# Stacking copies of the mixing matrices and activations issued by SyncE, a second accumulator for tile 1's convolution, and a reordered start in a two-layer conditioned FFN on eight cores

## The chip, the cores and the metric

The kernel runs as one program on 8 cores of one Trainium2 chip. Each core takes 8 of the 64 batches and computes them alone. The time is the device time in microseconds of the slowest core, as a median over runs. Engines: TensorE (PE), VectorE (DVE), ScalarE (ACT), GpSimd (POOL) and SyncE (SP), each with its own program in order; they meet through semaphores.

## The reference

Per batch x is 64 channels by 1024 columns. Cut to what matters:

```
c0  = grouped_conv1d(x, weight, K=9, groups=4) + (cond @ c_weight.T) + bias
x1  = x + c0 @ W0.T + b0 + 2 * sum_{top-2 experts} p_e * (c0 @ A_e.T) @ B_e
att = softmax(mlp(cond))                       # 8 kernels, gelu MLP of two layers
mix = einsum(att, weight_k); bias = att @ bias_k
c1  = mix @ x1 + bias                          # per batch a 64x64 matrix over channels
out = x1 + c1 @ W1.T + b1 + 2 * sum_e w_e * (c1 @ A_e.T) @ B_e   # thresholded gate
```

## The kernel before

A tile is two batches, 128 rows; a core has four. The program has eight steps n: 0 to 3 are layer 0 of tiles 0 to 3, 4 to 7 layer 1. Every fp32 operand is split into an fp16 high part and an fp16 rest, and a product is three matmuls: high x high, high x low, low x high (SPLITS).

A step is: fill the PSUM tile `mix` (layer 0: `conv`, 48 matmuls; layer 1: `mix_channels`, 32), `lift` it on DVE to `act` with the bias added, copy the high part on ACT (`high`, tile ah), subtract on DVE (`input_low`, tile al), then for each of 8 chunks k the gate columns into `gat[n % 2]` and the 1024 base columns into `acc[n % 2]`. DVE makes the expert weights (`gate0`, `weigh` to hw), PE transposes them (`turn`), ACT and DVE split them (`expert_high` to hwh, `expert_low` to hwl), and PE adds the experts. `add_x` adds the sum to res.

The weights come in pieces: a DMA by SP into one of six stage buffers, `split_high(p)` on ACT, `split_low(p)` on DVE. In the first steps PE follows a list written out by hand of triples `first(n, k, i)`: one product i of chunk k of tile n, one narrow and two wide matmuls, each waiting only for the piece's part that it reads. So tiles 0 and 1 are worked on side by side while weights arrive. The order on every engine is the order in which the code is written.

The band matrices of the convolution are made by PE (`spread_band`) and copied to SBUF: the high ones from acc[0] by ACT, the low ones from gat[0] and gat[1] by DVE (`band_low`). `split_x(t, e)` makes high and low parts of the convolution's input: the low part on DVE for tile 0 and on POOL for tile 1. `context` sums the conditioning into PSUM and ctxb; POOL computes its low operand cprodl.

In layer 1 two batches share the 128 rows, and their high and low parts are stacked for PE with small DMAs from SBUF to SBUF: `stack_x1(t)` copies x1h and x1l of tile t into x1s, `stack_mixed` copies halves of aggh and aggl (the mixing matrices, computed by `mixed_kernels` on DVE during n = 2, split by ACT and DVE during n = 3). POOL issues these and the two bias additions, `bias0(t)` and `bias1(t)`, DMAs of 512 KB that add a broadcast row to res. `mixed_bias` on PE (L1041) sums the mixed bias from wbs, whose low part DVE writes in `bias_low` (L750).

Of the kernel before, what the change touches and what calls it, by code (L numbers as in the profile page):

```python
# [7 lines left out]
ALU = mybir.AluOpType  # L8
# [4 lines left out]
P = 128  # L13
# [52 lines left out]
def adaln_ffn(nc, x, x_conv, cond_t, conv_w, w_l0, lora_b0, b_l0, mlp_w, mlp_b2, kern, bias_k,  # L66
# [5 lines left out]
    with ExitStack() as ctx:  # L72
# [134 lines left out]
        s_band_l = sem("s_band_l")  # L207
# [50 lines left out]


# [13 lines left out]
        def _(sp):  # L273
# [46 lines left out]
        def _(pool):  # L320
# [68 lines left out]
            def stack_x1(t):  # L389

                for part, there in enumerate((s_x1h, s_x1l)):
                    pool.wait_ge(there, t + 1)
                    for e in range(2):
                        pool.dma_start(x1s[batch_rows((e + part) % 2), t, e, :], (x1h, x1l)[part][batch_rows(e), :])\  # L394
                            .then_inc(s_x1s[t], 16)

            def stack_mixed():

                for tab, there in ((aggh, s_aggh), (aggl, s_aggl)):
                    for e in range(2):  # L400
                        pool.wait_ge(there, e + 1)
                        pool.dma_start(tab[batch_rows(1 - e), e, :, :], tab[batch_rows(e), e, :, :])\
                            .then_inc(s_aggs, 16)

            def bias1(t):
                stack_x1(t)
                pool.dma_start(res[:, t, :], b_l1.partition_broadcast(P), accum_op=ALU.add).then_inc(s_x1b[t], 16)
# [4 lines left out]
            for t in range(2, TILES):  # L412
                bias1(t - 2)
                if t == 2:
                    stack_mixed()
                bias0(t)
            for t in range(2, TILES):
                bias1(t)

        @block.scalar  # L420
        def _(act):
# [90 lines left out]

            act.dma_start(pair[CG:2 * CG, :, :], conv_w[:, PH - 1:PH - 1 + SPAN, :]).then_inc(s_pair[1], 16)
# [4 lines left out]
            context_high()  # L518
            split_x(0, 1)
# [19 lines left out]
            high(2)  # L539
            expert_high(1)  # L540
            split_high(shared_extra[0])
# [28 lines left out]
        def _(dve):  # L570
# [16 lines left out]
            def lift(n, halves=(0, 1)):  # L587
# [9 lines left out]
                for h in halves:  # L597
                    dve.wait_ge(s_fill, 2 * n + h + 1)
                    part = mix[:, h * HALF:(h + 1) * HALF]
# [182 lines left out]
            def band_low(b):  # L782
                dve.wait_ge(s_band_mm, 2 + b + 1)
                nc.vector.tensor_copy(band[:, 1, PH * b:PH * (b + 1), :],
                                      gat[b][:, :].rearrange("p (q o) -> p q o", q=PH)).then_inc(s_band_l, 1)
# [6 lines left out]
            def context():  # L792
# [4 lines left out]
                    out=ctxb[:, :, :], in0=acc[1][:, 0:NB * CH].rearrange("p (b o) -> p b o", b=NB), scalar=S_CONV,  # L797
# [7 lines left out]
            band_low(0)  # L805
            band_low(1)
# [6 lines left out]
            lift(1, (0,))  # L813
            split_low(0)
            lift(1, (1,))
            split_low(1)
            input_low(1, (0,))
            split_low(2)
            input_low(1, (1,))
            split_low(3)  # L820
# [4 lines left out]
            split_x(2, 0)  # L825
            split_x(2, 1)
            attention_logits()
            expert_low(0)
# [3 lines left out]
            lift(2)  # L832
            input_low(2)
            expert_low(1)
# [46 lines left out]
        def _(pe):  # L881
# [55 lines left out]
            def conv(n, halves=(0, 1)):  # L937

                for e in halves:
                    if n:  # L940
                        pe.wait_ge(s_lift, 2 * (n - 1) + e + 1)
                    for i, (a, b) in enumerate(SPLITS):
# [8 lines left out]
                        for win in range(2):  # L951
                            if n == 0:
                                pe.wait_ge((s_band_h, s_band_l)[b], win + 1)
# [232 lines left out]
```

## Time and profile before

| | |
|---|---|
| median of 3 runs | 135.36 us (135.11 to 135.78) |
| the profiled execution, its own time | 135.68 us |
| span of its slowest core (core 7) | 133.9 us, so 1.8 us lie around it |
| spans of all cores | 132.4 to 133.9 us |
| PE busy on core 7 | 129.0 us, 96% of the span |
| DVE, ACT, POOL busy | 91.2, 50.6, 36.5 us |
| granted TensorE clock | 0.999 to 1.000 on all cores |
| first chunk matmul on PE | 14.68 us, the first of five triples before 17.55 |
| x1l copies of tiles 1, 2 and 3 issued by POOL | 71.15, 82.20 and 95.92 us |
| first output issued by SP | 90.57 us |

Busy time is a share of the whole span; a timeline row gives the start and the length of one instruction or of a merged group (x2), and in brackets the idle time of the engine before it with what ended it. Wide matmuls are pipelined: a matmul of 512 columns is shown 0.38 us long, but the next one starts 0.22 us after it.

### The profile page before, as it was taken

The numbers are of one execution on the slowest core, as the hardware profiler recorded it, in microseconds if no ns is written. First come the engines' busy times: TensorE is split into PE (matmuls) and PEld (weight loads), VectorE is DVE, ScalarE is ACT, GpSimd is POOL, SyncE is SP. The second block draws the span as 40 slices with busy tenths as digits, with TensorE's granted clock in tenths as the row PEclk, the third lists the DMA queues.
The fourth block names the chain that finished last, engine by engine and source line by source line (L and its number), as shares of the span: only waits on it lengthen the run. The fifth ranks groups of instructions, "written<-read, shape, count | busy, mean of one in ns | idle before, by whom it ended". The sixth has DMA issues, their size and how long they took to land.

```text
span 133.9 us, 2571 instructions; the slowest of 8 cores (132.4 to 133.9 us)
## 1 busy us (share of the span) xinstructions
PE 129.0 (96%) x1013; PEld 74.2 (55%) x1013; DVE 91.2 (68%) x183; ACT 50.6 (38%) x85; POOL 36.5 (27%) x61
## 2 busy tenths in 40 slices
PE   6989999999999999999999999999999999999993
PEld 1458645556484647646445457456554646464562
DVE  3288999775897989998997598656580647045031
ACT  3447786994218625031943911304040104000000
POOL 6337988600020023005755054100620000000000
PEclk9999999999999999999999999999999999999999
DMA  3999999999999999813798868644374400022022
GB/s 61 192 293 305 295 325 321 316 336 315 330 320 300 277 328 268 212 43 70 209 202 217 155 127 196 119 88 157 86 130 98 154 10 0 0 85 77 0 78 78
DMA packets 7740, 24.01 MB, mean 179 GB/s; under 512 B 1200, under 2 KB 1584, under 8 KB 7728
## 3 DMA queue, kind: packets, MB, share of 16 engines
q1 hardware_dynamic: 5360, 17.17, 40.4%
q0 software_dynamic: 2192, 6.56, 24.0%
q8 instruction: 8, 0.13, 0.4%
q10 hardware_dynamic: 176, 0.11, 0.3%
q14 instruction: 4, 0.03, 0.1%
HBM read 19.51 MB, written 2.10 MB: 161 GB/s over the span
## 4 chain that ended last, share of the span: by engine, by line
PE 85%; DVE 6%; DMA 3%; issue 2%; ACT 1%; POOL 0%
PE acc L901 55%; PE gat L895 8%; PE acc L925 8%; PE mix L957 4%; DMA aggl<-aggl 3%; PE mix L976 3%; PE mix L1052 2%; PE acc L994 2%; DVE act L601 1%; PE gat L994 1%; DVE al L616 1%; ACT ah L439 1%; DVE xp L583 1%; PE gat L935 1%; DVE ctxb L796 1%
## 5 line engine op out<-in xcount | busy, mean ns | idle before, releaser
L901 PE MATMUL acc<-w,ah 128*128 128x512 f16 (+2 forms) x272 | 68.2, 367 | 0.0
L901 PE MATMUL acc<-w,al 128*128 128x512 f16 (+2 forms) x136 | 40.1, 366 | 0.0
L901 PEld LDWEIGHTS acc<-w,ah 128*128 128x128 f16 x272 | 24.7, 98 | 22.1
L573 DVE SCALAR_TENSOR_TENSOR w<-stage,w 128x1160 f16<-128x1160 f32 (+1 forms) x16 | 21.6, 1373 | 1.5 <-ACT w L424 1.5
L901 PEld LDWEIGHTS acc<-w,al 128*128 128x128 f16 x136 | 12.7, 98 | 12.7
L424 ACT ACTIVATE w<-stage 128x1160 f16<-128x1160 f32 (+1 forms) x16 | 18.1, 1161 | 1.9 <-DMA stage<-w_l_dram 1.8
L895 PE MATMUL gat<-w,ah 128*128 128x136 f16 (+1 forms) x128 | 16.2, 223 | 0.2 <-ACT ah L439 0.2
L439 ACT ACTIVATE ah<-act 128x512 f16<-128x512 f32 x16 | 9.5, 628 | 16.7 <-DVE act L607 9.3
L709 DVE SCALAR_TENSOR_TENSOR res<-acc,res 128x512 f32<-128x512 f32 (+2 forms) x9 | 5.4, 629 | 14.5 <-PE acc L925 14.5
L895 PEld LDWEIGHTS gat<-w,ah 128*128 128x128 f16 x128 | 10.8, 98 | 5.6 <-issue 0.7
L957 PE MATMUL mix<-band,xp 128*128 128x128 f16 x192 | 11.9, 219 | 0.8 <-DVE xp L583 0.5
L895 PE MATMUL gat<-w,al 128*128 128x136 f16 (+1 forms) x64 | 12.4, 223 | 0.0
L957 PEld LDWEIGHTS mix<-band,xp 128*128 128x128 f16 x192 | 11.0, 98 | 2.0 <-DVE xp L583 0.7
L616 DVE TENSOR_TENSOR al<-act,ah 128x512 f16<-128x512 f32 x16 | 10.9, 719 | 0.5 <-ACT ah L439 0.3
L387 POOL DMA_DIRECT2D res<-b_l_dram x4 | 3.7, 920 | 26.9 <-DVE res L693 26.9
L458 ACT ACTIVATE hwh<-gat 128x128 f16<-128x128 f32 x8 | 2.2, 275 | 21.0 <-PE gat L935 20.9
L607 DVE SCALAR_TENSOR_TENSOR act<-mix,aggb 128x512 f32<-128x512 f32 x8 | 5.2, 685 | 5.4 <-PE mix L976 5.4
L925 PE MATMUL acc<-lora,hwh 128*128 128x512 f16 (+2 forms) x34 | 8.5, 366 | 0.0
L394 POOL DMA_DIRECT2D x1s<-x1h x8 | 4.7, 632 | 12.8 <-ACT x1h L465 12.8
L447 ACT ACTIVATE ex<-lg,nmax 128x8 f32<-128x8 f32 x4 | 1.2, 297 | 17.9 <-DVE nmax L663 17.9
L394 POOL DMA_DIRECT2D x1s<-x1l x8 | 4.1, 521 | 12.2 <-DVE x1l L700 12.2
L895 PEld LDWEIGHTS gat<-w,al 128*128 128x128 f16 x64 | 6.4, 100 | 1.5
(130 smaller groups left out, 143.1 us busy)
## 6 DMA issues: line engine op xcount, KB each, us to landing
stage<-w_l_dram SPq DMA_DIRECT2D x8, 580.5 KB, 11.8
stage<-w_l_dram SPq DMA_DIRECT2D x8, 580.0 KB, 11.3
res<-b_l_dram POOLq DMA_DIRECT2D x8, 512.0 KB, 7.0
res<-x_dram SPq DMA_DIRECT2D x4, 512.0 KB, 15.8
out_dram<-res SPq DMA_DIRECT2D x7, 256.0 KB, 2.1
xc<-x_conv_dram SPq DMA_DIRECT2D x3, 516.0 KB, 8.2
stage<-lora_b_dram SPq DMA_DIRECT2D x2, 512.0 KB, 6.6
x1s<-x1h POOLq DMA_DIRECT2D x8, 128.0 KB, 4.9
```

What stands on the lines that cost most here:

```text
L394: pool.dma_start(x1s[batch_rows((e + part) % 2), t, e, :], (x1h, x1l)[part][batch_rows(e), :])\
L424: nc.scalar.activation(pieces[p][1], staged(p), ACT.Copy, scale=S_W).then_inc(s_split_h, 1)
L439: nc.scalar.activation(half_of(ah[:, n % 2], n, h), half_of(act32[:, n % 2], n, h), ACT.Copy)\
L573: return nc.vector.scalar_tensor_tensor(out=dst, in0=full, scalar=scale, in1=high, op0=ALU.mult, op1=ALU.subtract).then_inc(done, 1)
L607: nc.vector.scalar_tensor_tensor(out=half_of(act32[:, n % 2], n, h), in0=part.rearrange("p (j n) -> p j n", n=P), scalar=1.0 / S_AGG, in1= ...
L616: nc.vector.tensor_tensor(half_of(al[:, n % 2], n, h), half_of(act32[:, n % 2], n, h), half_of(ah[:, n % 2], n, h), ALU.subtract).then_inc ...
L709: nc.vector.scalar_tensor_tensor(out=res[:, t, cols], in0=sums(n, c0, c1), scalar=PSUM1, in1=res[:, t, cols], op0=ALU.mult, op1=ALU.add).t ...
L895: m = nc.tensor.matmul(gat[n % 2][:, 0:width], operand(n, a, k), w[:, k, b, L:L + width], start=(k == 0 and i == 0), stop=(k == KT - 1 and ...
L901: nc.tensor.matmul(sums(n, c0, c1), operand(n, a, k), w[:, k, b, c0:c1], start=(k == 0 and i == 0), stop=False)
L925: m = nc.tensor.matmul(sums(n, c0, c1), (hwh, hwl)[a][:, n % 2, :], lora[layer(n)][:, b, c0:c1], start=False, stop=(i == 2))
L957: m = nc.tensor.matmul(mix[:, g * P:(g + 1) * P], xp[:, n % 2, g, a, win:win + P], band[:, b, PH * win:PH * (win + 1), c0:c0 + CG], start= ...
L976: m = nc.tensor.matmul(mix[:, c0:c0 + CH], x1s[:, t, e, j * P:(j + 1) * P], part[:, e, t, :], start=(i == 0), stop=(i == 1))
```

## The change

- `stack_mixed` and `stack_x1` of tiles 1 to 3 are issued by SP, after the last weight piece; tile 3's stand between the second and third output. POOL keeps tile 0's, then issues bias0(2), bias1(0), bias0(3) and the rest. bias1 waits for x1h and x1l.
- Tile 1 is convolved into acc[1] instead of mix, so conv(1) no longer waits for lift(0). The context sum moves from acc[1] to gat[0], so PE waits for ctxb ahead of the first triple.
- The second low band copy goes from DVE to ACT.
- DVE does both halves of lift(1) ahead of split_low(0). ACT does high(1) ahead of split_high(2) as before, but hidden0 ahead of split_high(6).
- The list of triples holds three more of tile 1 (k = 3), ahead of tile 0's last ones; one base chunk of tile 1 moves ahead of experts(0).
- expert_low(0) moves between the halves of split_x(2), expert_low(1) ahead of input_low(2), and ACT's expert_high(1) between the halves of high(2).

```diff
-        s_band_l = sem("s_band_l")
+        s_band_l = [sem(f"s_band_l{i}") for i in range(2)]
...
+        def filled(n):
+            return acc[1] if n == 1 else mix
...
+            def stack_x1(t):
+
+                for part, there in enumerate((s_x1h, s_x1l)):
+                    sp.wait_ge(there, t + 1)
+                    for e in range(2):
+                        sp.dma_start(x1s[batch_rows((e + part) % 2), t, e, :], (x1h, x1l)[part][batch_rows(e), :])\
+                            .then_inc(s_x1s[t], 16)
+
+            def stack_mixed():
+
+                for tab, there in ((aggh, s_aggh), (aggl, s_aggl)):
+                    for e in range(2):
+                        sp.wait_ge(there, e + 1)
+                        sp.dma_start(tab[batch_rows(1 - e), e, :, :], tab[batch_rows(e), e, :, :])\
+                            .then_inc(s_aggs, 16)
+
+            stack_mixed()
+            stack_x1(1)
+            stack_x1(2)
             parts = [(t, c0, c1) for t in range(TILES) for c0, c1 in out_parts(t)]
             for i, (t, c0, c1) in enumerate(parts):
+                if i == 2:
+                    stack_x1(3)
                 sp.wait_ge(s_o, i + 1)
...
+            def bias1(t):
+                pool.wait_ge(s_x1h, t + 1)
+                pool.wait_ge(s_x1l, t + 1)
+                pool.dma_start(res[:, t, :], b_l1.partition_broadcast(P), accum_op=ALU.add).then_inc(s_x1b[t], 16)
...
-            for t in range(2, TILES):
-                bias1(t - 2)
-                if t == 2:
-                    stack_mixed()
-                bias0(t)
-            for t in range(2, TILES):
+            stack_first()
+            bias0(2)
+            bias1(0)
+            bias0(3)
+            for t in range(1, TILES):
                 bias1(t)
...
+            def band_low1():
+                act.wait_ge(s_band_mm, 4)
+                nc.scalar.activation(band[:, 1, PH:2 * PH, :], gat[1][:, :].rearrange("p (q o) -> p q o", q=PH),
+                                     ACT.Copy).then_inc(s_band_l[1], 1)
...
             context_high()
+            band_low1()
             split_x(0, 1)
...
-            split_high(2)
-            for p in range(3, 7):
+            for p in range(2, 6):
                 split_high(p)
             hidden0()
+            split_high(6)
...
-            high(2)
+            high(2, (0,))
             expert_high(1)
+            high(2, (1,))
...
-                    in0=acc[1][:, 0:NB * CH].rearrange("p (b o) -> p b o", b=NB), scalar=S_CONV,
+                    in0=gat[0][:, 0:NB * CH].rearrange("p (b o) -> p b o", b=NB), scalar=S_CONV,
...
-                    if n:
+                    if n >= 2:
                         pe.wait_ge(s_lift, 2 * (n - 1) + e + 1)
...
-            for n, k, i in ((0, 0, 0), (0, 0, 2), (0, 1, 0), (0, 0, 1), (0, 1, 2)):
-                first(n, k, i)
             pe.wait_ge(s_ctx, 1)
...
-            chunk(1, 3, gate=False)
+            chunk(1, 4, gate=False)
             turn(0)
-            chunk(1, 4, gate=False)
+            chunk(1, 5, gate=False)
             experts(0)
             conv(2)
-            chunk(1, 5, gate=False)
             turn(1)
```

The first place is DVE's start, from the low band copies to the weights' first low parts. Here is DVE's order of before; act<-mix is a lift, al an input_low, w a split_low.

```order
L784 CAST band<-gat 128x512 x2
L583 TENSOR_TENSOR xp<-xc,xp 128x4x129
L790 TENSOR_SCALAR fsc<-cond 128x64
L583 TENSOR_TENSOR xp<-xc,xp 128x4x129
L796 SCALAR_TENSOR_TENSOR ctxb<-acc,fsc 128x512
L601 TENSOR_TENSOR act<-mix,ctxb 128x4x8x16 x2
L616 TENSOR_TENSOR al<-act,ah 128x8x64 x2
L601 TENSOR_TENSOR act<-mix,ctxb 128x4x8x16
L573 SCALAR_TENSOR_TENSOR w<-stage,w 128x1160
L601 TENSOR_TENSOR act<-mix,ctxb 128x4x8x16
L573 SCALAR_TENSOR_TENSOR w<-stage,w 128x1160
L616 TENSOR_TENSOR al<-act,ah 128x8x64
```

And DVE's order of the change at the same place (act<-acc is tile 1's lift).

```order
L807 CAST band<-gat 128x512
L606 TENSOR_TENSOR xp<-xc,xp 128x4x129
L813 TENSOR_SCALAR fsc<-cond 128x64
L606 TENSOR_TENSOR xp<-xc,xp 128x4x129
L819 SCALAR_TENSOR_TENSOR ctxb<-gat,fsc 128x512
L624 TENSOR_TENSOR act<-mix,ctxb 128x4x8x16 x2
L639 TENSOR_TENSOR al<-act,ah 128x8x64 x2
L624 TENSOR_TENSOR act<-acc,ctxb 128x4x8x16 x2
L596 SCALAR_TENSOR_TENSOR w<-stage,w 128x1160 x3
L639 TENSOR_TENSOR al<-act,ah 128x8x64
```

One band copy is gone, and tile 1's two lifts stand together ahead of three split_low.

The second place is DVE after gate0(0), which ends in hw; lg begins gate0(1). Before:

```order
L623 SCALAR_TENSOR_TENSOR hw<-gat,winv,wsel 128x128
L583 TENSOR_TENSOR xp<-xc,xp 128x4x129 x2
L715 TENSOR_TENSOR alg<-mix,mb 8x8
L718 TENSOR_REDUCE anm<-alg 8x1
L573 SCALAR_TENSOR_TENSOR hwl<-gat,hwh 128x128
L633 TENSOR_SCALAR lg<-gat 128x8
```

The same place of DVE in the change:

```order
L646 SCALAR_TENSOR_TENSOR hw<-gat,winv,wsel 128x128
L606 TENSOR_TENSOR xp<-xc,xp 128x4x129
L596 SCALAR_TENSOR_TENSOR hwl<-gat,hwh 128x128
L606 TENSOR_TENSOR xp<-xc,xp 128x4x129
L738 TENSOR_TENSOR alg<-mix,mb 8x8
L741 TENSOR_REDUCE anm<-alg 8x1
L656 TENSOR_SCALAR lg<-gat 128x8
```

hwl (expert_low(0)) moved ahead of the second half of split_x(2).

The third place is POOL's queue from its first bias additions. Before:

```order
L387 DMA res<-b_l_dram 128x1024 x2
L394 DMA x1s<-x1h 64x1024 x2
L394 DMA x1s<-x1l 64x1024 x2
L407 DMA res<-b_l_dram 128x1024
L402 DMA aggh<-aggh 64x256 x2
L402 DMA aggl<-aggl 64x256 x2
L387 DMA res<-b_l_dram 128x1024
```

The same place of POOL's queue in the change:

```order
L411 DMA res<-b_l_dram 128x1024 x2
L423 DMA x1s<-x1h 64x1024 x2
L423 DMA x1s<-x1l 64x1024 x2
L411 DMA res<-b_l_dram 128x1024
L416 DMA res<-b_l_dram 128x1024
L411 DMA res<-b_l_dram 128x1024
L416 DMA res<-b_l_dram 128x1024 x3
```

The four aggh and aggl copies left POOL's queue for SP's, where they stand behind the last weight piece, followed by the x1s copies of tiles 1 and 2.

## Rows read from the trace of the kernel before

**Rows 1.** Busy time by engine in windows: us of window, each engine, clock, DMA share, GB/s.
```profile
62.70:71.00 8.30, 8.02 (x43) 3.66 (x42) 7.49 (x15) 5.42 (x8) 4.15 (x7) 1.00 0.80 178
...
sum 133.90, PE 129.01 PEld 74.19 DVE 91.25 ACT 50.58 POOL 36.48; mean PE 9.92 PEld 5.71 DVE 7.02 ACT 3.89 POOL 2.81
```

**Rows 2.** The chain that ended last, start of the program: start us, us, what.
```profile
9.43 0.62 PE mix L957 x8
...
16.06 0.69 DVE act L601
...
17.55 0.22 PE gat L895
...
18.20 0.06 PE gat L895
...
18.26 0.43 PE acc L901 x2
```

**Rows 3.** Timeline of core 7's start: start us, us, engine, line, what, [idle before].
```profile
7.01 1.46 DVE L784 CAST band<-gat 128x512 f16<-128x512 f32 x2 [2.70 <-PE gat L994]
...
7.66 1.16 POOL L345 TENSOR_TENSOR cprodl<-aggb,cprodh 128x512 f16<-128x512 f32 x1 [1.12 <-ACT cprodh L505]
...
8.39 0.98 DVE L583 TENSOR_TENSOR xp<-xc,xp 128x516 f16<-128x516 f32 x1
...
10.88 2.23 POOL L324 TENSOR_TENSOR xp<-xc,xp 128x516 f16<-128x516 f32 x2 [2.07 <-ACT xp L431]
...
11.97 1.25 ACT L439 ACTIVATE ah<-act 128x512 f16<-128x512 f32 x2 [0.64 <-DVE act L601]
...
12.63 1.63 DVE L616 TENSOR_TENSOR al<-act,ah 128x512 f16<-128x512 f32 x2
...
13.12 2.21 ACT L424 ACTIVATE w<-stage 128x1160 f16<-128x1160 f32 x2
...
14.79 1.35 DVE L573 SCALAR_TENSOR_TENSOR w<-stage,w 128x1160 f16<-128x1160 f32 x1
```

**Rows 4.** The same stretch of the timeline on core 0.
```profile
6.88 0.69 DVE L583 TENSOR_TENSOR xp<-xc,xp 128x516 f16<-128x516 f32 x1
...
7.00 1.58 POOL L345 TENSOR_TENSOR cprodl<-aggb,cprodh 128x512 f16<-128x512 f32 x1 [0.74 <-ACT cprodh L505]
```

**Rows 5.** Timeline of PE and ACT: turn(0), its copy hwh, mixed_bias.
```profile
33.98 0.27 PE L935 MATMUL gat<-ident,hw 128*128 128x128 f32 x1
...
34.29 0.28 ACT L458 ACTIVATE hwh<-gat 128x128 f16<-128x128 f32 x1 [1.70 <-PE gat L935]
...
49.03 0.38 PE L1041 MATMUL mix<-wbs,onesh 128*128 128x512 f16 x1
```

**Rows 6.** Timeline of DVE: gate0(0), split_x(2), attb, bias_low.
```profile
30.84 0.17 DVE L633 TENSOR_SCALAR lg<-gat 128x8 f32<-128x8 f32 x1 [0.81 <-PE gat L895]
...
33.09 1.30 DVE L583 TENSOR_TENSOR xp<-xc,xp 128x516 f16<-128x516 f32 x2
...
42.52 0.19 DVE L736 TENSOR_SCALAR attb<-gat 128x32 f32<-128x32 f32 x1 [0.63 <-PE gat L1033]
...
47.10 0.68 DVE L750 TENSOR_TENSOR wbs<-wbk,wbs 8x512 f16<-8x512 f32 x1
```

**Rows 7.** Timeline of DVE, POOL and PE at the stacking of aggl.
```profile
64.90 0.86 DVE L573 SCALAR_TENSOR_TENSOR aggl<-agg,aggh 64x256 f16<-64x256 f32 x2
...
65.60 1.03 POOL L402 DMA_DIRECT2D aggl<-aggl  x2 [0.50 <-DVE aggl L573]
...
70.84 0.19 PE L976 MATMUL mix<-aggh,x1s 128*128 128x64 f16 x1 [0.28 <-DMA aggl<-aggl]
```

**Rows 8.** DMA issues: out<-in, queue, count, KB each, us from issue to landing.
```profile
aggl<-aggl POOLq DMA_DIRECT2D x2, 32.0 KB, 4.4
...
out_dram<-res SPq DMA_DIRECT2D x1, 64.0 KB, 1.6
```

**Rows 9.** Spans and clocks of the cores.
```profile
core 5: 133.4 us, clock 1.000
```

More of the change, by code:

```diff
@@ L387, in bias0, with stack_first @@
                 pool.dma_start(res[:, t, :], b_l0.partition_broadcast(P), accum_op=ALU.add).then_inc(s_xb[t], 16)
-            def stack_x1(t):
+            def bias1(t):
+                pool.wait_ge(s_x1h, t + 1)
+                pool.wait_ge(s_x1l, t + 1)
+                pool.dma_start(res[:, t, :], b_l1.partition_broadcast(P), accum_op=ALU.add).then_inc(s_x1b[t], 16)
+            def stack_first():
                 for part, there in enumerate((s_x1h, s_x1l)):
-                    pool.wait_ge(there, t + 1)
+                    pool.wait_ge(there, 1)
                     for e in range(2):
[L394 to L407, printed above, removed]
+                        pool.dma_start(x1s[batch_rows((e + part) % 2), 0, e, :], (x1h, x1l)[part][batch_rows(e), :])\
+                            .then_inc(s_x1s[0], 16)
             bias0(0)
             bias0(1)
-            for t in range(2, TILES):
-                bias1(t - 2)
-                if t == 2:
-                    stack_mixed()
-                bias0(t)
-            for t in range(2, TILES):
+            stack_first()
[3 more added lines that the diff above has]
+            for t in range(1, TILES):
                 bias1(t)
@@ L598, in lift @@
                     dve.wait_ge(s_fill, 2 * n + h + 1)
-                    part = mix[:, h * HALF:(h + 1) * HALF]
+                    part = filled(n)[:, h * HALF:(h + 1) * HALF]
                     if layer(n) == 0:
@@ L780, in pair_low, with band_low0 @@
                 low(pairs[0:2 * CG, 1, :, :], pair[:, :, :], pairs[0:2 * CG, 0, :, :], S_CONV, s_pair_l)
[L782 to L785, printed above, removed]
+            def band_low0():
+                dve.wait_ge(s_band_mm, 3)
+                nc.vector.tensor_copy(band[:, 1, 0:PH, :],
+                                      gat[0][:, :].rearrange("p (q o) -> p q o", q=PH)).then_inc(s_band_l[0], 1)
             def side_bias():
@@ L796, in context @@
                 nc.vector.scalar_tensor_tensor(
-                    out=ctxb[:, :, :], in0=acc[1][:, 0:NB * CH].rearrange("p (b o) -> p b o", b=NB), scalar=S_CONV,
+                    out=ctxb[:, :, :], in0=gat[0][:, 0:NB * CH].rearrange("p (b o) -> p b o", b=NB), scalar=S_CONV,
                     in1=fsc[:, :].unsqueeze(1).broadcast_to([P, NB, CH]), op0=ALU.mult, op1=ALU.add)\
@@ L804, in _ @@
             pair_low()
-            band_low(0)
-            band_low(1)
+            band_low0()
             split_x(0, 0)
@@ L812, in _ @@
             input_low(0)
-            lift(1, (0,))
+            lift(1)
             split_low(0)
-            lift(1, (1,))
             split_low(1)
+            split_low(2)
             input_low(1, (0,))
-            split_low(2)
+            split_low(3)
             input_low(1, (1,))
-            split_low(3)
             for p in range(4, 8):
@@ L825, in _ @@
             split_x(2, 0)
+            expert_low(0)
             split_x(2, 1)
             attention_logits()
-            expert_low(0)
             gate0(1)
@@ L832, in _ @@
             lift(2)
+            expert_low(1)
             input_low(2)
-            expert_low(1)
             attention_spread()
@@ L1001, in context @@
                 pe.wait_ge(s_ones, 1)
+                pe.wait_ge(s_band_l[0], 1)
                 for i, (part, there) in enumerate(((cprodh, s_cprodh), (cprodl, s_cprodl))):
                     pe.wait_ge(there, 1)
-                    m = nc.tensor.matmul(acc[1][:, 0:NB * CH], onesh[:, :], part[:, :, :].rearrange("p b o -> p (b o)"),
+                    m = nc.tensor.matmul(gat[0][:, 0:NB * CH], onesh[:, :], part[:, :, :].rearrange("p b o -> p (b o)"),
                                          start=(i == 0), stop=(i == 1))
```

17 lines of the change are left out of this document (10 added, 7 removed).

## The prediction

> **What bounds the kernel now.** I read the windows first. TensorE (PE) is busy 129.01 of 133.90 us on core 7, the slowest core, so 4.9 us is all that an edit outside PE's own work can give [rows 1]. The chain of work that ended last shows where the 4.9 us lie: the first chunk matmuls start at 14.7 us, the sixth triple begins at 17.55, and from there to the last output PE follows PE, except for the 0.28 us (8.30 less 8.02) in the window 62.70:71.00 [rows 1, 2]. So the change can earn at two places only: ahead of 17.55 us, and at the first matmul on x1s at 70.84 us [rows 7]. After that nothing in the chain waits for VectorE (DVE) or a DMA until the tail, which is not edited.
>
> The start is DVE's and GpSimd's (POOL's). Conv(0) waits at 9.43 for the low part of x_conv, which DVE takes 0.98 us for; the same operation takes 0.69 on core 0. POOL's subtraction stood beside the first, 7.66 to 8.82 [rows 2, 3]. On core 0 it is the other way round: DVE's began first (6.88) and took 0.69, and POOL's took 1.58 instead of 1.16 [rows 4]. So whichever of the two starts second is held: DVE's ended 0.55 us after POOL's on core 7, POOL's 1.01 after DVE's on core 0. The Trainium skill, "SBUF — State Buffer", section "Who interferes with whom", has this as a lock between GpSimd and a DVE instruction with two SBUF inputs, taken whole by whichever starts first. By that rule the trace agrees (0.98 against 0.69, 1.58 against 1.16), and the rule speaks against this change: moving DVE's start earlier is worth nothing where GpSimd already holds the lock.
>
> **The start, edit by edit.** One of DVE's two band casts (1.46 us for the pair) goes to ScalarE (ACT). DVE's split_x(0, 0) can then start at about 7.01 + 0.7 = 7.7 instead of 8.39, level with POOL's 7.66 [rows 3]. If DVE wins, it ends at 8.4 and not 9.37. Conv(0)'s wait (9.43) shrinks to PE's own pace, some 0.55 us, and context, lift(0) and high(0) all come 0.55 earlier. Conv(1) writes acc[1] and no longer waits for lift(0); it runs from about 11.1 to 13.8, and the first chunk triple starts there rather than at 14.7. But input_low(0) now starts at 12.63 - 0.55 = 12.1, in the middle of POOL's two subtractions for tile 1 (10.88 to 13.11). In the profile the first of DVE's pair was already held there (1.63 us for two) [rows 3]. Held again, it ends at the same 13.6 and the pair at 14.26: DVE has lost its 0.55. Behind it both lifts of tile 1 now stand ahead of split_low(0): 14.2 + 2 x 0.65 = 15.5 (0.69 each [rows 2], 0.65 back to back), and split_low(0), 1.35 us, ends at 16.8; before, it started at 14.79 and ended at 16.14 [rows 2, 3]. So PE does four triples from 13.8 (the third waits for ACT's second weight copy, which ends at 15.33 or little earlier), then waits for split_low(0): the fifth at 16.85, the sixth at 16.85 + 0.43 + 0.06 = 17.3, instead of 17.55 [rows 2, 3]. Gain at the start: **g = 0.25 us**. Bounds: 0.1 if POOL also wins at 7.66 (only the lift wait goes, and the two lifts still delay split_low(0)); 0.75 if DVE wins both times, or on a core whose POOL work is over by 12 us (high(1) at 15.3 + 1.25 then frees the sixth triple at 16.6 to 16.8) [rows 3].
>
> Supply of weights does not stop PE here: it has three more triples (tile 1, k = 3) to fill the time, so the last triples of k = 7 come no earlier than before. hidden0 stands ahead of one weight copy on ACT; that copy has more than 1 us until its first reader.
>
> **The middle.** The three triples moved ahead of gate0(0) take 3 x 0.49 = 1.47 us, so DVE's gate chain, at 30.84 before, starts at 30.84 - g + 1.47 = 32.06 [rows 6]. From there two chains run to mixed_bias. PE needs 49.03 - 30.84 - 1.47 = 16.72 us [rows 5, 6]. DVE had 47.10 + 0.68 - 30.84 = 16.94 us from its gate to the end of bias_low, with a 0.63 us wait ahead of attb in it [rows 6]. That wait closes. Two new ones open: expert_low(0) now stands before split_x(2, 1) and waits for ACT's hwh, which needs turn(0). Turn(0) comes 33.98 - 30.84 = 3.14 us after the gate's start before, and 2.9 now (four gate chunks behind it instead of five, so 0.18 less) [rows 5, 6]; hwh is done 34.29 + 0.28 - 33.98 = 0.6 us later, at +3.5 [rows 5]. DVE is free at 33.09 - 30.84 + 0.6 = +2.85 [rows 6], so 0.64 us are idle, with gate0(1), add_x(0), attention and lift(2) queued behind it. expert_low(1), now ahead of input_low(2), waits 0.3 us more for ACT's high(2) half and hwh. Sum: 16.94 - 0.63 + 0.64 + 0.3 = 17.25 us, against PE's 16.72, so PE waits **0.5 us** at mixed_bias for wbl. Before, it had 1.25 us of slack there. PE stands at 32.06 + 17.25 = 49.3 instead of 49.03: 0.3 us later than before, whatever else is gained. In general it is 0.5 - g later. The nearest bounds for the 0.5: 0 if hwh comes as early as before, 0.9 if the start's gain makes the hwh wait longer still.
>
> Further on the cover is thinner but holds: by the same shift low(3), hwl(2) and aggb stay ahead of their readers on PE.
>
> **Stacking.** Before, POOL issued the four small aggh/aggl copies behind the 512 KB bias of tile 0 in its own queue: aggl's two halves were ready by 65.76, issued 65.60 to 66.63, and landed 4.4 us after issue [rows 7, 8]. PE waited until 70.84: 0.28 us of idle, and 0.16 by which the last wide matmul (0.38) outlasts its slot (half of 0.43); so it could have gone on at 70.40, 0.44 us sooner [rows 2, 5, 7]. SyncE (SP) issues them now, behind only the last weight piece. The trace has no such copy on SP; the nearest rows bound it: 1.6 us (64 KB out, SP) and 4.4 us (the same copy on POOL) [rows 8]. I take 2.5, since its neighbours on SP are the former kind but the engines are shared. DVE's chain reaches aggl some 1.0 us later (1.5 later at bias_low, less 0.5 of idle before gate0(3)): 66.8 + 0.4 issue + 2.5 = 69.7. PE arrives at 70.40 + 0.3 = 70.7: no wait, which gives back **0.44 us**. The Trainium skill, "DMA: Bandwidth & Descriptors", section "Queues, rings and completion order", says that each DMA engine takes the queues in turn, packet by packet, so a copy on SP's queue need not follow POOL's bias; the 4.4 us behind the bias fits that, and no row here shows it for SP. SP waits in order, so its own queue was checked: the x1s copies of tiles 1 and 2 are due by 82 us, outputs begin at 90.6, and tile 3's stand after the second output, before the third one is due. POOL's bias of tiles 2 and 3 only gets earlier. Cost: nothing; uncovered, an output would be late by the wait for x1l, under 2 us, off the tail.
>
> **Sum on core 7.** -0.25 + 0.5 - 0.44 = -0.2 us: span 133.7, and with the 1.8 us that lie around the span 135.5, against its own 135.68. The median of the runs is 135.36, that is 0.3 lower. The wait of 0.28 to 0.44 us at x1s stands on core 7 alone; core 5 (133.4 us) [rows 9] has none and gains only g - 0.5, so by the same sum it ends near 133.65. The slowest core of a run is thus about where it was. I forecast **135.3 us**, no change beyond 0.5% (0.68 us, about what a measurement of this kernel can tell).
>
> **Rivals.**
> *Full start gain (0.30).* It is decided by which of two starts 0.05 us apart comes first, at 7.7 and at 12.0. DVE first both times gives g = 0.75, and if hwh is early too the middle costs nothing. Core 7: -0.75 + 0.5 - 0.44 = -0.7, or down to -1.2 without the middle's wait: 134.2 to 134.8. For it: core 0's order [rows 4], and core 7's own pair, of which the second half ran free [rows 3]. Against: the middle's chain is DVE arithmetic that g does not shorten.
> *Late chain reaches the stacking* (0.17), the slower case: POOL wins at 7.7, g = 0.1; PE is 0.4 late at mixed_bias, gate0(3) starts 1.1 late, aggl ends at 66.9, and if SP's copy needs the 4.4 us of POOL's (behind the last weight piece, sharing the engines with two 512 KB biases) it lands at 71.7, with PE waiting since 70.8. Sum 0.4 + 0.9 - 0.44 = +0.9: 136.2 us. It decides from about 3.6 us of landing on.
> *The stacking gain does not count* (0.10): the slowest core is one that had no wait at x1s; 0.5 - g = +0.25 there: 135.6 us, from the median.
> The forecast itself has 0.43. Its own range is 134.9 to 135.7.
>
> **Numbers.** Faster takes nearly all of the first rival (0.27), slower nearly all of the second (0.17), the rest is no change (0.56). The range runs from within the first to the second rival: 134.4 to 136.1.
>
> **What would show it.** Sixth triple at 17.3 (17.55 before); input_low(0)'s first half longer than 0.9 us, POOL at its side. A wait of about 0.5 us of PE on DVE's wbs at mixed_bias, and DVE idle some 0.6 us before hwl. No wait of PE at the first x1s matmul, with aggl landing 2 to 3 us after SP's issue. The forecast is wrong if mixed_bias shows no wait (then faster), or if PE waits for aggl again (then slower).

## The result, and the profile after

| | before | after |
|---|---|---|
| median of 6 runs each, same chip | 135.4 us (135.11 to 135.78) | 141.81 us (141.11 to 142.04) |
| ratio, 95% interval | | 1.0464 (1.0434 to 1.0495) |
| span of the slowest core, profiled execution | 133.9 us (core 7) | 140.2 us (core 6) |
| start of the first x1s matmul, median of the 8 cores | 70.1 us | 74.2 us |

Slower by 6.4 us, where no change was forecast. Where it went shows in one view, the chain that ended last, on core 6 (start us, us, what):

```profile
66.76 0.43 DVE aggl L596
67.19 0.24 SPq L329
67.44 0.04 issue
67.48 8.15 DMA aggl<-aggl
75.63 0.25 issue
75.88 1.86 PE mix L997 x32
77.75 3.06 PE acc L922 x12
80.81 1.29 PE acc L946 x6
```

A DMA of 32 KB stands in it with 8.15 us, and PE waits for it. In the chain of before (core 7) the copies stood there too, with 4.49 us, but PE waited only the 0.28 us of [rows 7]:

```profile
66.11 4.49 DMA aggl<-aggl
70.60 0.25 issue
70.84 1.09 PE mix L976 x32
71.94 2.59 PE acc L901 x12
```

The timeline of core 6 of the changed kernel puts the issues in order:

```profile
63.18 0.33 SPq L292 DMA_DIRECT2D stage<-lora_b_dram  x1
...
64.54 0.93 POOL L411 DMA_DIRECT2D res<-b_l_dram  x1 [1.40 <-DVE res L716]
...
65.14 1.24 POOL L416 DMA_DIRECT2D res<-b_l_dram  x1
65.17 1.19 SPq L329 DMA_DIRECT2D aggh<-aggh  x2
...
66.32 0.86 DVE L596 SCALAR_TENSOR_TENSOR aggl<-agg,aggh 64x256 f16<-64x256 f32 x2
66.76 1.44 SPq L329 DMA_DIRECT2D aggl<-aggl  x2
...
75.88 0.21 PE L997 MATMUL mix<-aggh,x1s 128*128 128x64 f16 x1 [4.42 <-DMA aggl<-aggl]
```

SP issues aggl at 66.76. That is 1.16 us after POOL did on core 7 before (65.60, [rows 7]), but only because core 6 started late: the median of the eight cores is 65.2 us in both kernels. POOL has by then issued bias0(2) and bias1(0), 512 KB each, and PE sits idle for 4.42 us. All eight cores wait there, 3.3 to 4.8 us. The issues of the profile's last part answer to [rows 8]:

```profile
aggh<-aggh SPq DMA_DIRECT2D x2, 32.0 KB, 6.9
aggl<-aggl SPq DMA_DIRECT2D x2, 32.0 KB, 7.8
```

From its issue to its landing (when the queue signals that it has arrived) aggl takes 7.8 us, where POOL's queue needed 4.4. And the traffic of core 6 from 68 to 73 us (queue, kind: packets, MB, share of 16 engines):

```profile
q0 software_dynamic: 234, 0.87, 93.5%
q1 hardware_dynamic: 215, 0.11, 10.0%
```

q0 is POOL's queue, q1 SP's. The single packets in the trace say what they are: most of q1's are the copies' rows of 512 bytes, 256 in all, so 16 for each of the 16 DMA engines as a mean, taking 0.04 us each; most of q0's are bias packets of 4096 bytes, 0.33 us each and 0.36 as a mean. Between the copies' first and last packet (67.5 to 74.7 us on core 6) 232 bias packets start, about one to each of SP's. They are not spread evenly: in the first 4 us 92 copy packets start beside 163 of the biases, in the last 3.2 us, as the biases run out, 164 beside 69. Before, POOL's queue moved the same copies as 64 packets of 2048 bytes, with bias0(2) behind them. The windows answer to [rows 1] (us of window, PE, PEld, DVE, ACT, POOL busy, granted clock, DMA share, GB/s):

```profile
62.70:71.00 8.30, 8.30 (x51) 4.27 (x49) 7.66 (x16) 5.42 (x8) 2.28 (x3) 1.00 0.83 179
71.00:75.90 4.90, 0.48 (x4) 0.05 (x2) 1.27 (x2) 0.00 (x0) 0.00 (x0) 0.92 0.91 203
75.90:78.00 2.10, 2.10 (x34) 1.82 (x35) 0.91 (x2) 0.19 (x1) 0.00 (x0) 0.50 0.01 4
78.00:80.00 2.00, 2.00 (x10) 0.86 (x9) 1.87 (x4) 1.94 (x3) 0.00 (x0) 0.86 0.00 0
```

Behind the wait, after PE had nothing to do for 4.42 us, the granted clock of TensorE is 0.50, the 1.2 GHz level, for some 2 us. The 32 matmuls of mix take 1.86 us where the chain of before had 1.09, the next 12 base matmuls 3.06 where it had 2.59: 1.24 us more. From the first x1s matmul to the end of the span, before took 63.06 us on core 7 and the changed kernel 64.32 on core 6 (64.3 to 65.9 on the eight, median 64.8).

So on the slowest core: 4.42 of wait in place of 0.28, mixed_bias 0.89 later (49.92 for 49.03, this core's start was late in this execution), and 64.32 for 63.06 behind: 4.14 + 0.89 + 1.26 = 6.3 us, the difference of the spans.

The start answers to [rows 3, 4]. Core 0 of the changed kernel:

```profile
7.01 0.69 DVE L807 CAST band<-gat 128x512 f16<-128x512 f32 x1 [2.69 <-PE gat L1015]
7.62 0.69 DVE L606 TENSOR_TENSOR xp<-xc,xp 128x516 f16<-128x516 f32 x1
...
12.00 1.29 DVE L639 TENSOR_TENSOR al<-act,ah 128x512 f16<-128x512 f32 x2
13.21 1.31 DVE L624 TENSOR_TENSOR act<-acc,ctxb 128x512 f32<-128x512 f32 x2
14.44 4.04 DVE L596 SCALAR_TENSOR_TENSOR w<-stage,w 128x1160 f16<-128x1160 f32 x3
```

```profile
7.66 1.66 POOL L369 TENSOR_TENSOR cprodl<-aggb,cprodh 128x512 f16<-128x512 f32 x1 [1.24 <-ACT cprodh L521]
9.59 2.48 POOL L348 TENSOR_TENSOR xp<-xc,xp 128x516 f16<-128x516 f32 x2 [0.27 <-ACT xp L447]
```

DVE starts 0.04 us ahead of POOL and keeps its 0.69 us; POOL's subtraction is the one held (1.66 for 1.16). And POOL's pair for tile 1 starts at 9.59 (10.88 in [rows 3]) and is over at 12.07, when DVE has just come to al (12.00), whose pair runs free in 1.29 us. So split_low(0) starts at 14.44. The sixth triple begins at 16.36 on this core (17.07 before), at 16.35 as the median of the cores (17.15 before).

The middle, core 0 again, answers to [rows 5, 6]:

```profile
31.12 0.17 DVE L656 TENSOR_SCALAR lg<-gat 128x8 f32<-128x8 f32 x1 [0.60 <-PE gat L916]
...
34.70 0.29 DVE L596 SCALAR_TENSOR_TENSOR hwl<-gat,hwh 128x128 f16<-128x128 f32 x1 [0.64 <-ACT hwh L474]
...
41.52 0.29 DVE L596 SCALAR_TENSOR_TENSOR hwl<-gat,hwh 128x128 f16<-128x128 f32 x1 [0.33 <-ACT hwh L474]
...
47.58 0.68 DVE L773 TENSOR_TENSOR wbs<-wbk,wbs 8x512 f16<-8x512 f32 x1
```

```profile
48.37 0.38 PE L1063 MATMUL mix<-wbs,onesh 128*128 128x512 f16 x1 [0.36 <-issue]
```

DVE is idle 0.64 and 0.33 us ahead of its two hwl, and PE 0.36 us ahead of mixed_bias. The view names no releaser, but wbs ends at 47.58 + 0.68 = 48.26, 0.1 us before it. The wide matmul ahead of mixed_bias outlasts its slot by 0.16 us, so PE really loses 0.36 + 0.16 = 0.52 us. From lg to mixed_bias are 17.25 us.

### The profile page after: what moved, and what is told of

Read it like the earlier page. It is cut to its first block, busy times and chain, and to the rows that moved or that the text cites. A ratio compares the mean times of both kernels' runs of the same rounds, so it can differ in the third digit from the quotient of the medians.

```text
span 140.2 us, 2573 instructions; the slowest of 8 cores (137.1 to 140.2 us)
## 1 busy us (share of the span) xinstructions
PE 131.0 (93%) x1013; PEld 75.9 (54%) x1013; DVE 90.8 (65%) x182; ACT 50.7 (36%) x86; POOL 27.6 (20%) x45
## 2 busy tenths in 40 slices
DMA packets 8316, 24.01 MB, mean 171 GB/s; under 512 B 1200, under 2 KB 1840, under 8 KB 8304
## 4 chain that ended last, share of the span: by engine, by line
PE 67%; DVE 18%; DMA 8%; issue 4%; ACT 1%; DVEq 0%; SPq 0%; ACTq 0%
PE acc L922 44%; PE gat L916 6%; DMA aggl<-aggl 6%; PE acc L946 5%; PE mix L997 3%; DVE w L596 3%; PE mix L978 2%; DMA pair<-conv_w_dram 2%; PE acc L978 2%; DVE res L716 2%; DVE al L639 2%; DVE xc L784 2%; PE acc L1015 2%; PE gat L1015 2%; DVE act L624 1%
## 5 line engine op out<-in xcount | busy, mean ns | idle before, releaser
L411 POOL DMA_DIRECT2D res<-b_l_dram x4 | 3.6, 898 | 44.0 <-DVE res L716 44.0
L978 PEld LDWEIGHTS mix<-band,xp 128*128 128x128 f16 x144 | 9.2, 104 | 0.8
L978 PE MATMUL mix<-band,xp 128*128 128x128 f16 x144 | 9.5, 230 | 0.0
L997 PE MATMUL mix<-aggh,x1s 128*128 128x64 f16 x64 | 5.0, 205 | 4.4 <-DMA aggl<-aggl 4.4
L997 PEld LDWEIGHTS mix<-aggh,x1s 128*128 128x128 f16 x64 | 4.7, 106 | 5.2 <-issue 4.9
L416 POOL DMA_DIRECT2D res<-b_l_dram x4 | 4.2, 1047 | 16.2 <-DVE x1l L723 16.2
```

Of the source, the lines that this page charges most:

```text
L978: m = nc.tensor.matmul(filled(n)[:, g * P:(g + 1) * P], xp[:, n % 2, g, a, win:win + P], band[:, b, PH * win:PH * (win + 1), c0:c0 + CG], ...
L997: m = nc.tensor.matmul(mix[:, c0:c0 + CH], x1s[:, t, e, j * P:(j + 1) * P], part[:, e, t, :], start=(i == 0), stop=(i == 1))
```

## The experiments

Four theories were set against each other. A: the small packets of SP's queue get their turns between bias packets, and there are 16 per engine as a mean. B: a copy issued by SP is slow by itself. C: the copies stand behind something in SP's own queue, or their bytes count. D: the edits of start and middle cost the time. The ratio of each run is to the kernel before on the same chip, whose median was 135.4 to 136.3 us.

**The copies on POOL, ahead of the biases.** The change, with SP's stack_mixed gone and in its place:

```diff
+            def stack_mixed():
+
+                for tab, there in ((aggh, s_aggh), (aggl, s_aggl)):
+                    for e in range(2):
+                        pool.wait_ge(there, e + 1)
+                        pool.dma_start(tab[batch_rows(1 - e), e, :, :], tab[batch_rows(e), e, :, :])\
+                            .then_inc(s_aggs, 16)
...
             stack_first()
+            stack_mixed()
             bias0(2)
```

> The changed kernel with one edit: the four aggh and aggl copies are issued by POOL again, straight behind tile 0's x1s copies and ahead of bias0(2) and bias1(0); SP keeps the x1s copies of tiles 1 to 3, and the start and the middle stay as changed. Theory A (the small rows on SP's queue, alternating with POOL's bias packets, cost the time): no wait of PE above 0.5 us at the first x1s matmul, aggl lands 2 to 3 us after issue, the clock stays near 1.0, and the time is 135.0 to 135.8 us. Theory D (the edits of the start and the middle cost it): the wait may go, but the time stays at 140 to 142 us. Theory B (a copy issued by SP is slow by itself) expects the same as A here.

136.03 us, ratio 0.9988 (0.9963 to 1.0012), clock 0.999 to 1.000, spans 132.6 to 133.8. No core waits at the first x1s matmul. The issues:

```profile
aggh<-aggh POOLq DMA_DIRECT2D x2, 32.0 KB, 1.7
aggl<-aggl POOLq DMA_DIRECT2D x2, 32.0 KB, 1.7
```

The whole loss is gone with this one edit; D falls. The ratio is also what the rest of the change and the copies' new place on POOL are worth together: nothing that can be measured.

**SP issues, the biases wait.** The change, plus one line:

```diff
             stack_first()
+            pool.wait_ge(s_aggs, 16 * 4)
             bias0(2)
```

> The changed kernel, with SP still issuing the aggh and aggl copies; POOL now waits until all four have landed before it issues bias0(2) and bias1(0), so no bias packets are in flight beside them. Theory A (alternation with the bias packets): aggl lands 1.8 to 3 us after SP's issue instead of 7.4 to 8.2, PE's wait at the first x1s matmul is 0 to 0.5 us, 135.0 to 135.8 us. Theory B (SP's copy of this shape is slow by itself, whoever else uses the engines): aggl lands some 7 us after issue as in the changed kernel, wait 3 to 4.5 us, 141 to 142 us. Theory C (the copies stand behind the last weight piece in SP's queue): as B, since the piece is still ahead of them.

136.07 us, ratio 0.9984 (0.9961 to 1.0008). No wait of PE. Issues and timeline of core 5:

```profile
aggh<-aggh SPq DMA_DIRECT2D x2, 32.0 KB, 2.1
aggl<-aggl SPq DMA_DIRECT2D x2, 32.0 KB, 1.8
```

```profile
64.76 1.15 SPq L329 DMA_DIRECT2D aggh<-aggh  x2
...
66.35 1.08 SPq L329 DMA_DIRECT2D aggl<-aggl  x2
...
69.01 0.93 POOL L411 DMA_DIRECT2D res<-b_l_dram  x1 [6.27 <-DMA aggl<-aggl]
```

The same instruction on the same queue, behind the same weight piece, lands in 1.8 us when neither bias is in flight. B falls, and so does C as far as it speaks of what stands ahead on SP. So SP's queue alone does not cost the time, nor do the two biases alone (the run above has them right behind the copies): the two together do.

**The kernel before, with only stack_mixed moved to SP.** POOL's four copies between bias1(0) and bias0(2) are removed, and SP calls

```diff
                 load_piece(p)
+            stack_mixed()
             parts = [(t, c0, c1) for t in range(TILES) for c0, c1 in out_parts(t)]
```

> The kernel before with one edit: the four aggh and aggl copies are issued by SP, behind the last weight piece. Start, middle and the other stacking stay as before; POOL issues tile 0's x1s copies, bias1(0) and bias0(2) without the four between them. Theory A: both biases are in flight when SP's copies come, so aggl lands 6 to 8 us after issue, PE waits 3 to 5 us at the first x1s matmul (0.3 before), the clock falls behind the wait, and the time is 139.5 to 142 us. Theory D (start and middle cost the time, not the stacking): 135.2 to 136 us.

141.21 us, ratio 1.0366 (1.0304 to 1.0428). aggl lands 8.3 us after issue, all cores wait 2.3 to 4.2 us, and seven of eight show a clock of 0.987 or 0.988. The slowest:

```profile
75.04 0.21 PE L975 MATMUL mix<-aggh,x1s 128*128 128x64 f16 x1 [4.20 <-DMA aggl<-aggl]
```

So this half of the change alone brings most of the loss, in either frame.

**Half the packets.** aggh and aggl in one table; SP sends two copies of 64 KB, once both parts are there:

```diff
-        aggh = sb("aggh", [P, 2, TILES, CH], F16)
-        aggl = sb("aggl", [P, 2, TILES, CH], F16)
+        agghl = sb("agghl", [P, 2, 2, TILES, CH], F16)
+        aggh, aggl = agghl[:, :, 0, :, :], agghl[:, :, 1, :, :]
...
+                for e in range(2):
+                    sp.wait_ge(s_aggh, e + 1)
+                    sp.wait_ge(s_aggl, e + 1)
+                    sp.dma_start(agghl[batch_rows(1 - e), e, :, :, :], agghl[batch_rows(e), e, :, :, :])\
+                        .then_inc(s_aggs, 16)
```

> The changed kernel with aggh and aggl in one table, so that SP sends two copies of 64 KB with rows of 1024 bytes instead of four of 32 KB with rows of 512: the same bytes in half the packets, 8 instead of 16 for each DMA engine. The biases are in flight as in the changed kernel. Theory A (each packet of SP's queue waits for one 0.33 to 0.43 us bias packet): 8 x 0.37 = 3 us from the last issue to the landing instead of 6, both copies issued only once aggl is ready; so PE's wait falls by 1.5 to 3 us and the time to 137 to 139.5 us. Theory C (bytes, or what stands ahead in the queue, set the landing): wait and time stay as in the changed kernel, 141 to 142 us.

142.49 us, ratio 1.0467 (1.0415 to 1.0520): as slow as the change, as theory C expected, and A's 137 to 139.5 us was missed. PE waits 3.1 to 4.0 us:

```profile
74.99 1.87 PE L997 MATMUL mix<-agghl,x1s 128*128 128x64 f16 x32 [3.89 <-DMA agghl<-agghl]
```

The packets show where the time stood. From the first to the last of the 128 it is 2.3 to 3.2 us (5.8 to 7.5 for the 256 of the change), as expected from 8 turns. But the first one moves only 3.6 to 4.4 us after SP's issue, which itself comes 1.6 us later than aggh's in the change, since it waits for aggl. The weight piece ahead of them on SP isn't what they wait for: its last packet started 3.1 to 5.1 us before their first. Another reading fits as well: here and in the change, on all eight cores, the last copy packet starts 0.4 to 0.5 us after the last bias packet, as if the copies were through only when the biases are. This run doesn't decide between that and A's turns with a late start.

**The same with the biases held.** It asks whether that late start belongs to the wide copies. The edit is the line of the second run, with 16 * 2.

> The kernel with aggh and aggl in one table and two copies of 64 KB in rows of 1024 bytes on SP, whose first packet moved 3.3 to 4.9 us after issue; here POOL holds bias0(2) and bias1(0) back until both have landed. If the biases in flight cause that late start too, the first packet comes 1.3 to 2 us after issue as in the kernel with small rows and held biases, the copies land within 3 us, PE does not wait, and the time is 0.997 to 1.001 of before's. If the late start belongs to the wide copies, the landing still takes over 4 us, PE waits 0.5 us or more, ratio 1.005 to 1.02.

135.74 us, ratio 1.0005 (0.9985 to 1.0025). (The late start that the expectation gives as 3.3 to 4.9 us was 3.6 to 4.4.) The first packet comes 1.1 to 1.2 us after issue, the last by 68.4 us, and PE does not wait for the copies:

```profile
agghl<-agghl SPq DMA_DIRECT2D x2, 64.0 KB, 2.0
```

The biases in flight thus cause the late start of the wide copies as well. How they hold the first packet back, no run shows.

**One bias ahead.** In the change, POOL waits for s_aggs between bias0(2) and bias1(0).

> The changed kernel, SP still issuing the aggh and aggl copies; POOL issues bias0(2) as before them but holds bias1(0) back until all four have landed. Half of the bias packets are in flight instead of all. Theory A: bias0(2) has 128 packets, 8 for each DMA engine, some 3 us at 0.37 us each, and they started about 3 us before aggl is issued; so the copies alternate with few of them, aggl lands 2 to 4 us after issue, PE waits 0 to 1 us and the time is 135.2 to 137 us. Theory C (SP's own queue ahead of the copies sets the landing) has been put aside by the run in which both biases wait; the same theory in a weaker form, that any one bias in flight is enough for the whole delay, expects 140 to 142 us.

136.74 us, ratio 1.0077 (1.0032 to 1.0121): between none and both, as A said; the landing (2 to 4 us) and the wait (up to 1) were put too low.

```profile
aggl<-aggl SPq DMA_DIRECT2D x2, 32.0 KB, 4.9
```

Three cores wait for it, 1.0 to 1.7 us, the clock stays at 1.000 on all:

```profile
71.79 0.19 PE L998 MATMUL mix<-aggh,x1s 128*128 128x64 f16 x1 [1.68 <-DMA aggl<-aggl]
```

The longest wait for aggl is 0, 1.7 and 4.8 us with none, one and two biases in flight. The packets don't alternate on every core: on cores 1 and 7, 241 and 238 of the 256 copy packets start only after the last bias packet.

**Smaller bias packets.** bias0(2) and, in the same way, bias1(0) as two DMAs of 512 columns each:

```diff
+                if t == 2:
+                    for c in (0, HALF):
+                        pool.dma_start(res[:, t, c:c + HALF], b_l0[c:c + HALF].partition_broadcast(P),
+                                       accum_op=ALU.add).then_inc(s_xb[t], 16)
+                    return
```

> The changed kernel with bias0(2) and bias1(0) each issued as two halves of 512 columns, so that their packets are 2048 bytes instead of 4096: the same bytes, twice the packets. Theory A (one of the 16 packets per engine of SP's copies waits for one bias packet each time): bias packets of about 0.2 us instead of 0.33 to 0.43, so the copies need 16 x 0.2 = 3.2 us instead of 5.9; PE's wait falls from 3.3 to 4.8 us to 1 to 2.5 us and the time to 137.5 to 140 us. Theory E (the copies get through only when the bytes of both biases have gone, whatever the packets): wait and time as in the changed kernel, 141 to 142.5 us.

140.68 us, ratio 1.0382 (1.0333 to 1.0432), and PE waits 1.8 to 3.6 us:

```profile
aggl<-aggl SPq DMA_DIRECT2D x2, 32.0 KB, 6.6
```

That is less than in the change, but the time is outside what either theory gave. On core 6, 457 bias packets of 2048 bytes (0.19 us each as a mean) start between the first and last of the 256, that is 1.8 to each, where it was 0.9 of 4096 bytes (0.36 us). So if the queues take turns, one of SP's packets does not wait for one bias packet, but for about 4 KB of the biases here. The rival, that the copies are through only when both biases are, isn't quite true either: in this run the last copy packet starts 0.4 to 0.7 us ahead of the last bias packet. That two biases in flight make SP's copies late is shown; by what rule the two queues share the engines is not.

**PE kept busy.** What does the clock cost? The change, with idle work for PE ahead of the wait:

```diff
+                if t == 0:
+                    pe.wait_ge(s_lift, 2 * 4)
+                    for _ in range(17):
+                        nc.tensor.matmul(mix[:, 0:HALF], onesh[:, :], lora[0][:, 0, 0:HALF], start=True, stop=True)
                 pe.wait_ge(s_x1s[t], 16 * 4)
```

> The changed kernel with 17 idle matmuls of 512 columns (3.7 us at 0.22 us each) that PE does into mix ahead of its wait for aggl; nothing waits for them and mix is overwritten after. They fill most of PE's wait of 3.3 to 4.8 us. If the fall of the granted clock to 0.50 behind the wait costs what the rows say (mix of step 5: 1.86 us instead of 0.93 to 1.09, the 12 base matmuls behind it 3.06 instead of 2.59), the clock stays at 1.0 and the time falls by 1.0 to 1.5 us to 140.2 to 140.9 us. If the clock costs nothing of account, 141.5 to 142 us. On a core whose wait is under 3.7 us they cost the rest, 0.3 to 0.5 us.

139.62 us, ratio 1.0312 (1.0273 to 1.0350). Windows of the slowest core, PE's busy time and the clock:

```profile
72.00:74.00 2.00, 1.43 (x7) 0.47 (x5) 0.00 (x0) 0.00 (x0) 0.00 (x0) 1.00 0.88 178
74.00:76.00 2.00, 1.10 (x33) 1.06 (x34) 0.34 (x1) 0.00 (x0) 0.00 (x0) 1.00 0.09 25
```

The clock stays at 1.00 even over the 1.46 us wait left on this core. From the first x1s matmul to the end it is 63.1 to 63.5 us, near the 63.05 of before, where the change had 64.8: the clock is worth 1.6 us on the median core. The medians of the runs differ by 2.2 us (141.81 less 139.62, on different chips), and 139.62 is 0.6 us under the lower end of what was expected; the first x1s matmul of the slowest core also comes 1 us sooner here (74.90 for 75.88).

**DVE's order of the middle undone.** On top of the copies on POOL:

```diff
             split_x(2, 0)
-            expert_low(0)
             split_x(2, 1)
             attention_logits()
+            expert_low(0)
...
-            expert_low(1)
             input_low(2)
+            expert_low(1)
```

> The kernel with the four copies on POOL ahead of the biases (136.03 us beside 136.3 of before), and DVE's order of the middle as before: expert_low(0) behind attention_logits, expert_low(1) behind input_low(2). By the prediction's step for the middle, PE's wait of 0.4 to 0.5 us at mixed_bias closes, so mixed_bias comes 0.4 us sooner and the time is 0.3 to 0.5 us under that kernel's: a ratio to before of 0.994 to 0.997. The rival (the wait only moves to the next thing DVE is late for, hwl(0) on PE or aggb) expects the same as without the edit, 0.998 to 1.000.

134.84 us, ratio 0.9957 (0.9936 to 0.9978), the first version whose interval lies below that of no change. From lg to mixed_bias PE takes 16.72 us on every core, for 17.25 with the change's order, and does not wait:

```profile
48.24 0.38 PE L1063 MATMUL mix<-wbs,onesh 128*128 128x512 f16 x1
```

**The kernel before, copies ahead of bias1(0), all on POOL.**

```diff
-                bias1(t - 2)
+                stack_x1(t - 2)
                 if t == 2:
                     stack_mixed()
+                add_bias1(t - 2)
                 bias0(t)
```

> The kernel before with one edit on POOL: the four aggh and aggl copies are issued ahead of bias1(0) instead of behind it. Nothing is moved to SP. The prediction's term: aggl lands some 1.7 us after issue (measured so where POOL issues it ahead of the biases) instead of 4.4, so the wait of 0.28 us at the first x1s matmul on the slowest core goes, with 0.16 behind it; where the slowest core is one with no such wait nothing is gained. Time 0 to 0.4 us under before's, ratio 0.997 to 1.000. The rival (the bias of tile 0 now comes later and something waits for it) expects 1.002 or more.

135.70 us, ratio 0.9984 (0.9963 to 1.0004): at most 0.5 us, perhaps nothing. aggl lands in 1.7 us, no core waits. That is all that the stacking had to give.

**The x1s copies back on POOL, a slip and its repair.** Both runs start from the kernel with the copies on POOL and DVE's middle undone. The first try put the x1s copies in one loop with the last biases (`for t in range(1, TILES): stack_x1(t); bias1(t)`).

> The kernel with the four copies on POOL ahead of the biases and the middle as before (134.84 us beside 135.36 of before), and the x1s copies of tiles 1 to 3 also issued by POOL, each ahead of its bias1, as before the change. SP issues no copy at all. If moving those copies to SP is worth nothing (they are due late), the time is the same within 0.2 us, ratio to before 0.994 to 0.998. If their move to SP gives or costs something, it shows as more than 0.3 us.

142.38 us, ratio 1.0468 (1.0415 to 1.0520). Waits of PE and the timeline of POOL on core 3:

```profile
PE mix L986 <- DMA x1s<-x1l: 5.3, 1, 5.3
```

```profile
75.97 0.86 POOL L390 DMA_DIRECT2D res<-b_l_dram  x1 [7.92 <-DVE res L705]
76.79 1.14 POOL L402 DMA_DIRECT2D x1s<-x1h  x2
```

Tile 1's copies stood behind bias0(3), which waits 7.92 us for a sum; they were issued at 76.8 and not at 68, as SP does. Repaired:

```diff
             bias1(0)
+            stack_x1(1)
             bias0(3)
-            for t in range(1, TILES):
+            bias1(1)
+            for t in range(2, TILES):
                 stack_x1(t)
                 bias1(t)
```

> The run before this one put the x1s copies of tile 1 behind bias0(3), which waits for layer 0's last sum (75.97 us), so they were issued at 76.8 instead of 68 us and PE waited 5.3 us for them: it did not measure the move to SP. Here POOL issues them ahead of bias0(3), as the kernel before did, and all else stays as in that run: four mixing copies on POOL ahead of the biases, the middle as before, no copy on SP. If moving the x1s copies to SP is worth nothing, the time equals that of the same kernel with them on SP, ratio to before 0.994 to 0.997. If SP's side is worth something (POOL's queue holds them up past their use at 80 to 82 us), PE waits there and the ratio is above 0.999.

134.61 us, ratio 0.9921 (0.9893 to 0.9950), against 0.9957 (0.9936 to 0.9978) with those copies on SP, on another chip; the intervals overlap. Having the x1s copies on SP is worth nothing that these runs can tell, and the version with the lowest ratio has no copy on SP at all.

## Why the prediction was wrong

**The step that failed** is the landing of aggl on SP. It was taken at 2.5 us, with 1.6 and 4.4 as bounds; it measured 7.8. From it followed "no wait" and -0.44 us, where the trace shows a wait of 3.3 to 4.8 us, and with the biases held back the same copies landed in 1.8 us. The upper bound was the real mistake. POOL's 4.4 us [rows 8] was the landing behind one bias, in a queue that had bias0(2) behind the copies. On SP they have two biases beside them. The second rival named both, and still priced them by the 4.4 us of POOL's own queue. POOL issued bias0(2) at 66.62 on core 7 before, 1.02 us after it began with aggl's copies; on core 6 after it is 0.63 us ahead of SP's first for aggh. The diff shows that POOL's queue no longer holds bias0(2) back, and the prediction noted it only as "only gets earlier", a gain.

**The cited rule** was read for its comfort: a copy on SP need not follow POOL's bias, but it shares the engines with it, and the sum had no term for that. The Trainium skill, "DMA: Bandwidth & Descriptors", section "Queues, rings and completion order", says that each engine takes the queues in turn, packet by packet. The traces here agree only in part. In the change packets of both queues start in the same stretch, 256 of SP's beside 232 of POOL's on core 6. With POOL's packets halved it was 1.8 of them to each of SP's, and with one bias ahead two cores show nearly no alternation. Taking 16 turns per engine at 0.36 us, one estimates 5.8 us from first to last packet, and 5.8 to 7.5 were measured; but halving the number of SP's packets gained nothing, so the closeness of this estimate does not prove the turns.

**The clock** was left out: 1.3 us on the slowest core (64.32 less 63.06), 1.6 on the median one, on top of a wait of 4 us. No rival had a term for it.

**Start.** g was put at 0.25 us (bounds 0.1 and 0.75). The sixth triple came at 16.35 and not 17.3 (medians; 0.8 us gained on 17.15). The failing piece is "Held again", read off core 7, where POOL's pair for tile 1 began at 10.88. On the eight cores of before it began at 9.24 to 10.88, median 9.9, and six of the eight al pairs ran free in 1.30 to 1.32 us: cores 7 and 0 (1.63 and 2.24) were the exceptions. In the changed kernel the pair takes 1.29 to 1.40 us on six cores and 1.65 and 1.97 on two, and DVE's first subtraction runs free (0.69 to 0.70) on seven. The first rival's order, DVE first both times, was nearer the truth. The lock that the prediction cites from the Trainium skill ("SBUF — State Buffer", section "Who interferes with whom") did hold, with 1.66 for 1.16 us on POOL, but POOL paid.

**Middle.** 17.25 us from lg to mixed_bias was forecast and 17.25 measured, with the waits of 0.64 and 0.3 us ahead of the two hwl where they were put (0.64 and 0.33). PE's wait shows as 0.35 to 0.37 us on the eight cores, 0.52 with the 0.16 of the wide matmul before it, for the 0.5 forecast, and undoing the two moves gave back 0.53 us (17.25 less 16.72).

**Rivals.** "Late chain reaches the stacking" named the right mechanism and its condition (from 3.6 us of landing on), but with 4.4 us as its ceiling it ended at 136.2. Against the measured 141.8 the range's top of 136.1 was too low for the same reason: both bounds of the landing came from rows that show no such copy on SP beside POOL's biases.

With the copies on POOL ahead of the biases, forecast and measurement meet: no change, 0.9988. In part that is luck. The start had gained 0.8 us where 0.25 was put, and the ratio's interval (0.9963 to 1.0012) is too wide to show the difference.

## What to carry to other kernels

A small DMA moved to another engine's queue doesn't leave the traffic behind: it now shares the DMA engines with it. Count the bulk transfers that will be in flight at that moment (here 1.8, 4.9 and 7.8 us to landing with none, one and two of 512 KB), and prefer the same queue ahead of the bulk; if it must be another queue, hold the bulk back. When a move empties a slot in an in-order queue, ask what behind it starts sooner. And a wait of some 4 us on TensorE can cost more than its length, here 1.6 us more on the median core.

## What the runs showed that was not expected

- A 128 KB set of 512-byte rows on SP's queue lands in 1.8 us alone, 4.9 beside one 512 KB accumulating broadcast, 7.8 beside two; on POOL's own queue ahead of them in 1.7.
- POOL's queue moved the copies as 64 packets of 2048 bytes, SP's as 256 of 512: with everything issued by POOL the kernel has 7740 packets, with SP's share 8316, for the same 24.01 MB.
- The first packet on SP's queue comes 1.1 to 1.5 us after issue with no bias in flight, 1.9 to 3.5 in the change, 3.6 to 4.4 for the 64 KB copies.
- After a wait of PE of 4.4 us the clock was granted at 0.50 for about 2 us. After waits up to 1.7 us it stayed at 1.00 on every core. Between, cores differ: one that waited 2.2 us (smaller bias packets) shows a mean clock of 0.988, others that waited 3.3 to 3.9 us (there and in the run with half the packets) show 0.999 or 1.000.
